# Eight slots for scatter destinations, the merge's weighting on ScalarE, and a fourth pair buffer for the last image

**Profiler page.** The page is one execution under the profiler, slowest core; times in us unless marked ns, Lnnn a source line. Parts: engine busy times, 40 slices in busy tenths (PEclk is TensorE's granted clock), DMA queues, the critical chain, the costliest instruction groups (busy, mean ns, idle before and its releaser), DMA issues. The chain is left out here.

```text
span 1608.5 us, 39214 instructions
## 1 busy us (share of the span) xinstructions
PE 1429.0 (89%) x11632; PEld 1273.6 (79%) x11633; DVE 1119.8 (70%) x3497; ACT 902.8 (56%) x1732; POOL 1000.2 (62%) x933
## 2 busy tenths in 40 slices
PE   6989999997969999998989987878999999987882
PEld 5879999994537777777777767867999999977772
DVE  7777777775755787787788476755666656687775
ACT  4557888865746665655656453534555555544441
POOL 5778888873431276776777367676555555666553
PEclk9999999999979999999999798999999999999995
DMA  7530000009530021121111022222222222455434
GB/s 285 210 157 0 0 0 0 0 6 345 174 107 1 5 94 40 36 88 51 35 37 43 18 83 61 75 78 77 77 78 79 75 79 88 122 165 168 143 121 164
DMA packets 82831, 139.41 MB, mean 87 GB/s; under 512 B 14446, under 2 KB 59511, under 8 KB 82608
## 3 DMA queue, kind: packets, MB, share of 16 engines
q1 hardware_dynamic: 63024, 95.28, 18.5%
q0 software_dynamic: 17408, 34.65, 6.2%
q10 hardware_dynamic: 2304, 8.39, 1.3%
HBM read 74.03 MB, written 66.32 MB: 87 GB/s over the span
## 5 line engine op out<-in xcount | busy, mean ns | idle before, releaser
L807 POOL DMA_INDIRECT expert_out<-maps x288 | 298.9, 1038 | 217.4 <-DVE maps L1470 153.1
L773 POOL DMA_INDIRECT routed<-maps x256 | 260.5, 1018 | 143.2 <-issue 80.1
L1762 PE MATMUL ps<-x_sb,maps 128*128 x2304 | 286.4, 278 | 18.8 <-DVE maps L1470 17.0
L1744 PE MATMUL ps<-in_parts,w_parts 128*128 128x256 f32 x1728 | 247.5, 293 | 48.6 <-DVE in_parts L1463 46.9
L1762 PEld LDWEIGHTS ps<-x_sb,maps 128*128 128x128 f32 x2304 | 272.9, 194 | 21.7 <-issue 21.7
L1744 PEld LDWEIGHTS ps<-in_parts,w_parts 128*128 128x128 f32 x1728 | 219.9, 194 | 55.1 <-DVE in_parts L1463 47.3
L1000 ACT ACTIVATE maps<-ps,maps 128x256 f32<-128x256 f32 x576 | 226.9, 484 | 0.8 <-PE ps L1744 0.7
L992 ACT CAST in_parts<-ps 128x256 fp32r<-128x256 f32 x144 | 53.6, 372 | 296.1 <-PE ps L1753 296.1
L1623 PE MATMUL ps<-maps 128*128 128x512 f16 x768 | 190.5, 385 | 1.8 <-DVE maps L1243 1.7
L938 ACT ACTIVATE maps<-ps,small 128x1024 f32<-128x1024 f32 x96 | 106.7, 1112 | 90.3 <-PE ps L1623 90.3
L1538 PE MATMUL ps<-x_sb 128*128 128x128 f32 x1024 | 137.6, 278 | 3.9 <-DVE x_sb L1124 3.8
(11 more groups left out here) (207 smaller groups left out, 2867.7 us busy)
## 6 DMA issues: line engine op xcount, KB each, us to landing
x_sb<-routed SPq DMA_DIRECT2D x144, 136.0 KB
maps<-expert_out SPq DMA_DIRECT2D x16, 1024.0 KB, 5.7
maps<-gate_conv SPq DMA_DIRECT2D x27, 512.0 KB, 3.7
x_sb<-in_x SPq DMA_DIRECT2D x6, 2048.0 KB, 10.2
gate_conv<-maps SPq DMA_DIRECT2D x16, 512.0 KB, 2.9
gate_conv<-x_sb SPq DMA_DIRECT2D x16, 512.0 KB, 2.6
out<-x_sb ACTq DMA_DIRECT2D x16, 512.0 KB, 2.8
expert_out<-maps POOLq DMA_INDIRECT x288
```

Of the source, the lines that this page charges most:

```text
L773: nc.gpsimd.indirect_dma_start(out=routed, out_offset=bass.IndirectOffsetOnAxis(ap=place_u[:, 1 - s, i:i + 1], axis=0), in_=route_rows[:, ...
L807: nc.gpsimd.indirect_dma_start(out=expert_out, out_offset=bass.IndirectOffsetOnAxis(ap=y_to[:, slot, a:a + 1], axis=0), in_=y_rows[:, slot ...
L1744: ins = nc.tensor.matmul(up_bank(s, m), w1_parts[:, s, left, m * P:(m + 1) * P], in_parts[:, s, right, :], start=left == right, stop=left ...
L1762: ins = nc.tensor.matmul(ps[:, 1, (s * SUB + a) * P:(s * SUB + a + 1) * P], hid[:, s, m, a * P:(a + 1) * P], w2[:, ds(e, 1), m * P:(m + 1) ...
```

**Timings so far.**

| | before |
|---|---|
| median of 3 runs | 1611.73 us (1603.63 to 1612.03) |
| profiled execution | 1610.28 us, span 1608.5 us |
| TensorE busy (matmul) | 1429.0 us, 89% |
| VectorE busy | 1119.8 us, 70% |
| ScalarE busy | 902.8 us, 56% |
| GpSimd busy | 1000.2 us, 62% |
| first product L1744 | 1728 matmuls, 12 a block |
| second product L1762 | 2304 matmuls, 16 a block |
| first transposes L1753 | 2 a block |

**Computes.**

```python
# conv block, all 16 images: displaced blur of a 1x1 conv, gated, 1x1 conv, + x, batchnorm, relu
x = relu(batchnorm(x + conv1x1(displace(dpool(conv1x1(x))) * sigmoid(batchnorm(conv1x1(x))))))
t = tokens(x)                                   # (16, 1024, 128)
t = t + attention(layernorm(t))                 # softmax(n n^T / sqrt(128)) n
# experts on z = layernorm(t):  8 experts, 128 -> 512 -> 128, top 2
probs = softmax(z @ Wr + br)
top_p, top_idx = top_k(probs, 2)
weights = top_p / top_p.sum(-1, keepdims=True)
xe = norm(z) * ln_g[e] + ln_b[e]                # for each expert e
h = gelu(xe @ W1[e] + b1[e])
y = h @ W2[e] + b2[e]
t = t + weights[:, :, 0] * y[top_idx[0]] + weights[:, :, 1] * y[top_idx[1]]
out = t turned back to (16, 128, 32, 32)
```

**Modification.** The destinations get eight slots instead of four, and VectorE's wait for old scatters moves from the write of the destinations to the write of the result rows (`y_rows`), two blocks later in its list. The weighting of the second results moves from GpSimd, where it was one instruction for an image, to ScalarE, where it is eight, four in each of two steps. The pairs of the last image load into `hid`, which is free once all blocks are done; before, they took a buffer of the ring of three. After the last block ScalarE weights two images ahead of its output copies.

```diff
--- before.py
+++ after.py
@@ -334,7 +334,7 @@
         taken[0] = 0
         hid = part(2, HID_BLOCKS, TOK)
         y_rows = part(RING, SUB, P)
-        y_to = part(RING, SUB).bitcast(mybir.dt.uint32)
+        y_to = part(TURN, SUB).bitcast(mybir.dt.uint32)
         step_no = w_in[:, 0, 0:FFN_BLOCKS]
         biases = part(RING, BIASES)
 
@@ -476,6 +476,7 @@
         y_ready = sem("y_ready")
         y_stored = [sem(f"y_stored{k}") for k in range(RING)]
         pair_loaded = [sem(f"pair_loaded{k}") for k in range(MERGE)]
+        last_pair_loaded = sem("last_pair_loaded")
         weighted = sem("weighted")
         half_summed = sem("half_summed")
         summed = sem("summed")
@@ -510,6 +511,18 @@
 
             return e_odd if j % 4 == 3 else e_rows[:, 2 if j % 2 else j // 2 % 2, :]
 
+        def last_pair(b):
+
+            if b < PARTS[0] + MERGE:
+                return pair_rows[:, b % MERGE]
+            return hid.rearrange("p s m n -> p (s m n)").rearrange("p (t n) -> p t n", t=BLOCKS)
+
+        def last_loaded(b):
+
+            if b < PARTS[0] + MERGE:
+                return pair_loaded[b % MERGE], b // MERGE * 16 + 16
+            return last_pair_loaded, 16
+
         def odd_blocks(rows):
             return rows.rearrange("p (t k n) -> p t k n", k=2, n=P)[:, :, 1]
 
@@ -659,7 +672,9 @@
             blocks(sp, load, 1)
             results_stored(FFN_BLOCKS)
             for b in range(PARTS[0], IMAGES):
-                load_pair(b, b % MERGE, b // MERGE)
+                if b < PARTS[0] + MERGE:
+                    sp.wait_ge(summed, b - MERGE + 1)
+                sp.dma_start(last_pair(b), pairs[b]).then_inc(last_loaded(b)[0], 16)
             for c in range(MERGE):
                 sp.wait_ge(stored[c], 16 * len(range(c, IMAGES, MERGE)))
 
@@ -800,33 +815,17 @@
 
             def give(i, r, runs, k):
                 if runs(i - LAG):
-                    q, slot = i - LAG, (r - LAG) % RING
+                    q, slot, to = i - LAG, (r - LAG) % RING, (r - LAG) % TURN
                     pool.wait_ge(y_ready, q + 1)
                     settle(nc.gpsimd)
                     for a in range(SUB):
                         nc.gpsimd.indirect_dma_start(
-                            out=expert_out, out_offset=bass.IndirectOffsetOnAxis(ap=y_to[:, slot, a:a + 1], axis=0),
+                            out=expert_out, out_offset=bass.IndirectOffsetOnAxis(ap=y_to[:, to, a:a + 1], axis=0),
                             in_=y_rows[:, slot, a, :], in_offset=None, bounds_check=TOP * COLS - 1,
                             oob_is_err=False).then_inc(y_stored[slot], 16)
-                if k is not None:
-                    merge(k, r)
-
-
-            def weigh(b, c, k):
-                pool.wait_ge(pair_loaded[c], k * 16 + 16)
-                part = pair_rows[:, c, :, P:2 * P]
-                nc.gpsimd.tensor_tensor(part, part, share[:, ds(b * BLOCKS, BLOCKS), 1:2].to_broadcast([P, BLOCKS, P]),
-                                        ALU.mult).then_inc(weighted, 1)
-
-            def merge(k, r):
-                if r in MERGE_WEIGH:
-                    c = MERGE_WEIGH.index(r)
-                    weigh(k * MERGE + c, c, k)
 
             images(pool, norms)
             blocks(pool, give, WOVEN)
-            for b in range(PARTS[0], IMAGES):
-                weigh(b, b % MERGE, b // MERGE)
 
         @block.scalar
         def _(act):
@@ -1010,15 +1009,33 @@
                 act.wait_ge(out_ready, b + 1)
                 act.dma_start(out[ds(b, 1)].rearrange("a p n -> p (a n)"), out_cols[:, c, :]).then_inc(stored[c], 16)
 
+            def weigh(b, pair, half):
+                for t in range(4 * half, 4 * half + 4):
+                    ins = nc.scalar.activation(pair[:, t, P:2 * P], pair[:, t, P:2 * P], ACT.Copy,
+                                               scale=share[:, ds(b * BLOCKS + t, 1), 1])
+                if half == 1:
+                    ins.then_inc(weighted, 1)
+
             def merge(k, r):
+                for half in range(2):
+                    if r - half in MERGE_WEIGH:
+                        c = MERGE_WEIGH.index(r - half)
+                        if half == 0:
+                            act.wait_ge(pair_loaded[c], k * 16 + 16)
+                        weigh(k * MERGE + c, pair_rows[:, c], half)
                 if r in MERGE_TURN:
                     c = MERGE_TURN.index(r)
                     copy_sum(k * MERGE + c, c, k)
 
             images(act, exps)
             blocks(act, gelus, WOVEN)
-            for b in range(PARTS[0], IMAGES):
-                copy_sum(b, b % MERGE, b // MERGE)
+            for b in range(PARTS[0], IMAGES + 2):
+                if b < IMAGES:
+                    act.wait_ge(*last_loaded(b))
+                    for half in range(2):
+                        weigh(b, last_pair(b), half)
+                if b - 2 >= PARTS[0]:
+                    copy_sum(b - 2, (b - 2) % MERGE, (b - 2) // MERGE)
 
         @block.vector
         def _(dve):
@@ -1454,9 +1471,7 @@
                     nc.vector.tensor_tensor(w1_parts[:, s, 1, :], weights[:, 0:HIDDEN], w1_parts[:, s, 0, :],
                                             ALU.subtract).then_inc(w1_taken, 1)
                     dve.wait_ge(in_turned, i + 1)
-                    at_least(dve, y_stored[slot], (i - slot) * (16 * SUB // RING))
-
-                    nc.vector.scalar_tensor_tensor(y_to[:, slot], in_rows[:, slot, :, P + 1],
+                    nc.vector.scalar_tensor_tensor(y_to[:, r], in_rows[:, slot, :, P + 1],
                                                    step_expert[:, ds(i, 1)], in_rows[:, slot, :, P],
                                                    ALU.not_equal, ALU.add)
                     dve.wait_ge(in_high, i + 1)
@@ -1467,41 +1482,44 @@
                 if runs(i - 2):
                     q, s, slot = i - 2, r % 2, (r - 2) % RING
                     dve.wait_ge(down_done, q + 1)
+                    at_least(dve, y_stored[slot], (q - slot) * (16 * SUB // RING))
                     nc.vector.tensor_tensor(y_rows[:, slot],
                                             ps[:, 1, s * TOK:(s + 1) * TOK].rearrange("p (a n) -> p a n", a=SUB),
                                             biases[:, slot:slot + 1, HID_BLOCKS:BIASES].to_broadcast([P, SUB, P]),
                                             ALU.add).then_inc(y_ready, 1)
 
 
-            def add_first(b, c, k):
-                dve.wait_ge(pair_loaded[c], k * 16 + 16)
+            def add_first(b, pair):
                 for t in range(BLOCKS):
                     token = t_rows[:, ds(b * BLOCKS + t, 1), :].rearrange("p a d -> p (a d)")
-                    ins = nc.vector.scalar_tensor_tensor(token, pair_rows[:, c, t, 0:P],
+                    ins = nc.vector.scalar_tensor_tensor(token, pair[:, t, 0:P],
                                                          share[:, ds(b * BLOCKS + t, 1), 0], token, ALU.mult, ALU.add)
                 ins.then_inc(half_summed, 1)
 
-            def add_second(b, c, k):
+            def add_second(b, c, pair):
                 dve.wait_ge(weighted, b + 1)
                 dve.wait_ge(half_summed, b + 1)
-                at_least(dve, out_turned, k * MERGE)
                 nc.vector.tensor_tensor(sum_rows[:, c].rearrange("p (t n) -> p t n", t=BLOCKS),
-                                        t_rows[:, ds(b * BLOCKS, BLOCKS), :], pair_rows[:, c, :, P:2 * P],
+                                        t_rows[:, ds(b * BLOCKS, BLOCKS), :], pair[:, :, P:2 * P],
                                         ALU.add).then_inc(summed, 1)
 
             def merge(k, r):
                 if r in MERGE_FIRST:
                     c = MERGE_FIRST.index(r)
-                    add_first(k * MERGE + c, c, k)
+                    dve.wait_ge(pair_loaded[c], k * 16 + 16)
+                    add_first(k * MERGE + c, pair_rows[:, c])
                 if r in MERGE_SECOND:
                     c = MERGE_SECOND.index(r)
-                    add_second(k * MERGE + c, c, k)
+                    at_least(dve, out_turned, k * MERGE)
+                    add_second(k * MERGE + c, c, pair_rows[:, c])
 
             images(dve, tokens)
             blocks(dve, experts, WOVEN)
             for b in range(PARTS[0], IMAGES):
-                add_first(b, b % MERGE, b // MERGE)
-                add_second(b, b % MERGE, b // MERGE)
+                dve.wait_ge(*last_loaded(b))
+                add_first(b, last_pair(b))
+                dve.wait_ge(out_turned, b - MERGE + 1)
+                add_second(b, b % MERGE, last_pair(b))
 
         @block.tensor
         def _(pe):
```

**Predicted.** In the merges TensorE was taken to wait for VectorE, slowed by GpSimd's multiply and scatter waits; earlier blocks were bound by TensorE. 1611.7 - 27 (merges) - 4 (tail) - 1 (earlier blocks) = about 1580 us, range 1568 to 1597.

**After the run.** Faster: a run takes 4.1% less time than it did.

The kernel after takes 1543.83 us (median of 4 runs, 1541.93 to 1546.54) against 1611.88 us before (4 runs, 1603.63 to 1612.85). The ratio is 0.9586, with a 95% interval of 0.9555 to 0.9618: 68 us less, about twice what the forecast of 1580 us said.

A forecast was written before the change was run, and what follows sets the result against it.

The forecast's parts named there:

- That VectorE held TensorE up in the merges, and by what: Last 32 blocks: TensorE waits for VectorE, slowed by GpSimd's weighting multiply and idle for scatters at the destination write.
- 49 us of VectorE's time in sum: Merges: 29 us from adds freed of GpSimd's multiply, plus most of 24.0 us idle at the destination write.
- The size in the merges: Last 32 blocks: 27 us gained, to 4.3 us a block; TensorE's floor would let at most 45 us through.
- TensorE's floor of 3.8 us: Blocks with merges: 33 matmuls at 0.114 us each, TensorE's own least time a block.
- The earlier blocks are bound by TensorE: 1 us: Blocks before the merges: TensorE sets the pace, so the change gains only 1 us there.
- ScalarE takes the weighting without delay: Merges: eight multiplies of about 0.3 us, 1.2 us a step, fit into 2.6 us of ScalarE idleness.
- The way to a slower kernel that the forecast named: Merges: 0.48 us multiplies delay the cast, costing 46 us plus late pair loads; about 1630 us; slower given chance 0.03.
- The tail: After the last block: 4 us off, from the fourth image's own buffer and shorter adds; chain of turn and copy remains.
- The 3.76 us that the forecast read as the fourth image's loss: Tail: the fourth image waited 3.76 us for a load held back by a buffer; its own buffer would end that.

**Why the prediction was right about the direction and wrong about the size.**

**The main cause.** The forecast was 1580 us, 32 us less than before: 27 in the expert blocks that carry merges, 4 in the tail, 1 in the earlier blocks. The kernel took 1543.8 us, 68 us less. These come from two separate holds on VectorE: its wait for old scatters stood ahead of work that TensorE needed, and GpSimd's multiplies ran beside it and slowed it. With the eight slots and the moved wait alone the kernel took 1568.7 us, 42 us less than before; with everything but the moved wait it took 1582.4 us, 28.5 us less. By place, in the profiles: 40 us in the 33 block steps with merges, 17 us in the first 31 block steps, 5 us in the tail. Against the forecast the earlier blocks gave 18 us more and the merges 13 us more, which is most of the 36 us that it was short.

**That VectorE held TensorE up in the merges, and by what: right.** The forecast named GpSimd's multiply beside VectorE's adds and the wait for scatters at the destination write, 49 us of VectorE's time in sum. In the merges each gave about 21 us alone and both together 39.8 us. With an unused multiply of the old shape put back on GpSimd, the kernel took 1565.2 us, the adds went from 26.2 to 43.6 us, and the merges gave 18.6 us back, while the destination write waited 0.3 us. So, with eight slots, the multiply's place in GpSimd's queue did not matter, only that it ran beside VectorE. The Trainium skill, page "SBUF — State Buffer", section "Who interferes with whom", says that a VectorE instruction with two SBUF inputs contends with a GpSimd instruction that reads SBUF; the page's section "Summary: rules for kernel authors" says that the second one to issue is blocked fully until the first finishes. The trace agrees on the contention and about on its size: 2.19 us of adds became 4.34 us, longer by 2.15 us, a little more than the whole 1.92 us of the multiply. On the order it does not bear the rule out: with the unused multiplies, one cast that the profile starts 0.22 us ahead of a multiply still took 2.45 us, and the multiply 1.94 us, and beside all twelve multiplies it was VectorE that lost the time. Starts on GpSimd are rough in the profile, so which of the two came first at the memory is not shown.

**The size in the merges: the first step that failed.** The forecast counted 27 us, from 5.2 to 4.3 us a block (its reading of one 50 us stretch had given 5.3, and all the steps with merges measured 5.07). But 4.3 us is what VectorE needs in a step that holds eight adds, and only three steps in eight do. VectorE is busy 108.5 us in the 129 us of the stretch after, 3.3 us a block on average, and the steps are tied loosely enough to even out. The measured mean went from 167.3/33 = 5.07 to 127.5/33 = 3.86 us a block, TensorE's floor of 3.8 us that the forecast had worked out itself and then set aside: 39.8 us. TensorE's idle time ahead of its two products fell from 31.7 to 2.4 us; each of the two parts of the change alone took 13.0 and 16.6 us off it. The rest is TensorE's busy time in the stretch, 137.2 us before and 126.7 us after, for which the forecast had no term: the granted clock there was 0.96 on average and is 1.00 now, and the second product's matmuls take 276 instead of 286 ns. Before, TensorE was busy for 2.1 us of 1420 to 1425 us, and in the 5 us behind that the clock was 0.66 and 33 matmuls were issued, where 46 are at a clock of 1.00. It did not fall behind every wait: from 1460 to 1465 us TensorE was busy 2.1 us too, and the clock stayed at 1.00.

**"The earlier blocks are bound by TensorE: 1 us": wrong, and the largest miss.** That fits blocks 31 to 110, which gained 1.6 us, and is false of blocks 0 to 31, which gained 17.0 us. They run while GpSimd still issues the routing scatters of the last images, so a block costs it four issues of 0.96 to 1.0 us with 0.3 us between, 5.1 us in sum, and it falls behind. VectorE waited 31.6 us in all for scatters there. The forecast went by a full stretch of TensorE, 1350 to 1400 us, for all the earlier blocks; the stretch of 1050 to 1100 us, with 35 of 50 us of TensorE busy, said otherwise. With only the slots and the moved wait the first 31 block steps took 132.6 us, with only the rest 148.1 us, so this part is the moved wait's alone. It works in two ways. GpSimd waited 7.8 us for VectorE's bias add between 970 and 1100 us before, and 0.9 us after; the two engines had held each other up. Counted from block 0, GpSimd's last routing scatter came at 125.7 us before and at 118.9 us after. And with the wait two blocks later in the list, TensorE can run further ahead of GpSimd: at that last routing scatter 22 blocks had been scattered in both kernels, but VectorE had begun the input split of 25 blocks before, the next 0.1 us later, and of 28 after. At the 5.2 us a block of that stretch, two blocks are about 10 us by my estimate, kept when GpSimd's extra work ends. With the slots and the moved wait alone the count was 28 as well, and with the wait put back 25. The two come to 17 us. Neither way was tried by itself.

**ScalarE takes the weighting without delay: right.** Eight multiplies take 2.44 us, 0.31 us each, against an estimate of 0.3 us. ScalarE's idle time ahead of its cast of the block's input fell from 88.3 to 27.7 us over the merges, while the stretch became 40 us shorter. The way to a slower kernel that the forecast named, in which ScalarE's multiplies delay this cast and then TensorE, did not come about: the split waited 2.2 us for that cast in all.

**The tail: right in size, wrong in cause.** 4 us were forecast and 4.7 us measured (32.7 to 28.0 us). The forecast put it down to the new buffer of the last image first, and to shorter adds as well. With three buffers and all the rest the tail was 28.0 us too; with the weighting left on GpSimd it was 32.5 us. So the move of the weighting to ScalarE gives it: the first eight adds take 2.19 us without a GpSimd neighbour, where they took 5.48 us, and the fourth load lands by the time ScalarE comes to it in either case, though without its own buffer only just. How much of it is the shorter adds and how much the order in which ScalarE weights was not tried. The 3.76 us that the forecast read as the fourth image's loss was a wait of GpSimd, which ended at 1594.4 us; VectorE came to that image's adds only later, behind its sum of the third image:

```profile
1597.74 1.23 DVE L1488 TENSOR_TENSOR maps<-maps 128x1024 f32<-128x1024 f32 x1
1598.88 2.18 DVE L1480 SCALAR_TENSOR_TENSOR maps<-maps,chan_rows 128x128 f32<-128x128 f32 x8
```

Whether the fourth buffer would help while GpSimd weights was not tried.

**What to carry to other kernels.**

When work is taken off the engine that sets the pace, price the new pace by the next engine's floor over a whole round of steps, not by the longest step. Look for a wait that stands in an in-order list ahead of something urgent although only a later instruction needs it: moving it back by two blocks, for four more slots of a small tensor, was worth 42 us here, 17 of it in a stretch that the forecast had passed over. Read the first blocks of a stage apart from its steady part, since another stage's leftovers may still fill an engine's queue there.

**What the runs showed of the hardware.**

- A GpSimd multiply of 8 x 128 columns (1.93 us) that shares no data with VectorE makes eight two-input adds take 4.34 us instead of 2.19 us and a cast of 512 columns 2.06 us instead of 0.41 us. The multiply took 1.92 to 1.94 us in each of the twelve merges; none ran with VectorE idle, so what it takes alone is not shown. Beside VectorE's work in the last four merges of the kernel before, it took 2.00 to 2.54 us. The cast has one input in SBUF. The Trainium skill, page "SBUF — State Buffer", section "Who interferes with whom", counts a cast among the operations that can enter a two-port mode and then contend; the trace agrees, with 2.06 against 0.41 us.
- Twelve such multiplies, put into the kernel after, cost 12 x 1.93 = 23.1 us of GpSimd's time and 43.6 - 26.2 + 21.1 - 15.4 = 23.1 us of VectorE's, a price of one to one.
- Taking away one hold on VectorE made the other longer: with the multiplies gone and the old wait kept, the wait for scatters in the merges was 27.1 us against 20.5 us.
- TensorE's waits cost more than their length where the clock fell behind them: 12 matmuls took 2.93 us instead of 1.68 us behind a wait of 5.65 us, with a granted clock of 0.57 over those 10 us.
